# Edge stages: three one-hot chunks in one VectorE operation, and the second layer's two partial sums in one matmul of 512 columns

### What is the reference?

```python
m = x[src] * rel[edge_type]              # 256 wide, 400 relations
m = jnp.concatenate([m[:half] @ W_in, m[half:] @ W_out], 0)
agg = jax.ops.segment_sum(m * norm[dst][:, None], dst, num_segments=n)
```

### What was edited?

`HOT_ACT` goes from 2 to 1, so ScalarE makes one one-hot chunk and VectorE three; VectorE makes its three in one tensor-tensor comparison with broadcast operands, after a wait for ScalarE's chunk. In the second layer the high and low parts lie side by side, one matmul of 512 columns per tile replaces two of 256, the sum is copied out 512 wide, and the turning is done by two accumulating matmuls with the identity per half instead of one transpose. There the sums have one buffer and the turned sums another, where before each of two buffers held both.

```diff
@@ -43,7 +43,7 @@
 WIN = 80
 PAIRS = GROUPS // 2
 assert PAIRS % 2 == 0 and GROUPS_IN_RING == 4
-HOT_ACT = 2
+HOT_ACT = 1
 CLEAR_AT = 32
 WINDOWS = -(-NODES // WIN)
 ACC_W = NODES_PAD
@@ -411,17 +411,25 @@
         hot = s.sb("hot", [P, 2, RCHUNKS, GROUP * P], F32R)
         xg = s.sb("xg", [P, RING, DIM])
         rel_sb = xg[:, RING - RCHUNKS:RING, :]
-        m_hi = s.sb("m_hi", [P, 2, GROUP, DIM + 2], F32R)
-        m_lo = s.sb("m_lo", [P, 2, GROUP, DIM], F32R)
+        if first:
+            m_hi = s.sb("m_hi", [P, 2, GROUP, DIM + 2], F32R)
+            m_lo = s.sb("m_lo", [P, 2, GROUP, DIM], F32R)
+        else:
+            m_parts = s.sb("m_parts", [P, 2, GROUP, 2, DIM], F32R)
+            m_hi, m_lo = m_parts[:, :, :, 0], m_parts[:, :, :, 1]
         sel = s.sb("sel", [P, GROUPS_IN_RING, GROUP * WIN + P - WIN], F32R)
-        sums_sb = s.sb("sums_sb", [WIN, 2, DIM + 2])
+        sums_sb = s.sb("sums_sb", [WIN, 2, DIM + 2] if first else [WIN, 1, 2 * DIM])
         shifted = s.sb("shifted", [P, GROUP])
         win_base = s.sb("win_base", [P, 1])
         rg = [s.ps(f"rg{b}", [P, GROUP, DIM]) for b in range(2)]
         typ = [s.ps(f"typ{b}", [P, GROUP * P]) for b in range(2)]
         small = [s.ps(f"small{b}", [P, 512]) for b in range(2)]
-        sums = [v[:, 0:DIM + 2] for v in small]
-        sums_t = [v[:, 512 - (DC + 1) * WIN:].rearrange("p (k n) -> p k n", n=WIN) for v in small]
+        if first:
+            sums = [v[:, 0:DIM + 2] for v in small]
+            sums_t = [v[:, 512 - (DC + 1) * WIN:].rearrange("p (k n) -> p k n", n=WIN) for v in small]
+        else:
+            sums = [small[0][:]] * 2
+            sums_t = [small[1][:, 0:DC * WIN].rearrange("p (k n) -> p k n", n=WIN)] * 2
 
         def sel_at(q, t, width):
 
@@ -518,7 +526,7 @@
 
                 if q % 2 == 1:
                     act.wait_ge(summed, g // 2 + 1)
-                    act.copy(sums_sb[:, q // 2], sums[q // 2][0:WIN, :]).then_inc(sums_copied, 1)
+                    act.copy(sums_sb[:, q // 2 if first else 0], sums[q // 2][0:WIN, :]).then_inc(sums_copied, 1)
 
             def clear(c):
 
@@ -544,9 +552,10 @@
         def _(dve):
             dve.memset(rel_sb[:, FULL, :], 0.0).then_inc(rel_zero, 1)
             dve.memset(sel[:].bitcast(F32), 0.0).then_inc(filled, 1)
-            dve.memset(m_hi[:, :, :, DIM:].bitcast(F32), 0.0).then_inc(filled, 1)
-            dve.wait_ge(filled, 2)
-            dve.memset(m_hi[:, :, :, DIM:DIM + 1].bitcast(F32), 1.0).then_inc(filled, 1)
+            if first:
+                dve.memset(m_hi[:, :, :, DIM:].bitcast(F32), 0.0).then_inc(filled, 1)
+                dve.wait_ge(filled, 2)
+                dve.memset(m_hi[:, :, :, DIM:DIM + 1].bitcast(F32), 1.0).then_inc(filled, 1)
             dve.wait_ge(rel_in, 48)
             dve.tensor_copy(rel_hi[:], rel_sb).then_inc(rel_split, 1)
             dve.wait_ge(rel_split, 1)
@@ -558,12 +567,12 @@
 
             def one_hot(g, q, i):
 
-                dve.wait_ge(distances, HOT_ACT * (g + 1))
-
-                for c in range(HOT_ACT, RCHUNKS):
-                    ins = dve.tensor_scalar(hot[:, q % 2, c], typ[q % 2][:], K["type_of"][:, c:c + 1], None,
-                                            ALU.is_equal)
-                ins.then_inc(hot_done, 1)
+
+                dve.wait_ge(hot_act, g + 1)
+                rest = RCHUNKS - HOT_ACT
+                dve.tensor_tensor(hot[:, q % 2, HOT_ACT:], typ[q % 2][:].unsqueeze(1).to_broadcast([P, rest, GROUP * P]),
+                                  K["type_of"][:, HOT_ACT:].unsqueeze(2).to_broadcast([P, rest, GROUP * P]),
+                                  ALU.is_equal).then_inc(hot_done, 1)
 
             def message(g, q, i):
 
@@ -656,7 +665,7 @@
         @block.tensor
         def _(pe):
             pe.wait_ge(rel_split, 3)
-            pe.wait_ge(filled, 3)
+            pe.wait_ge(filled, 3 if first else 1)
 
             def spread_types(g, q, i):
 
@@ -671,7 +680,6 @@
             def relation_rows(g, q, i):
 
                 pe.wait_ge(hot_done, g + 1)
-                pe.wait_ge(hot_act, g + 1)
                 for t in range(GROUP):
                     for c in range(RCHUNKS):
                         for part in (rel_hi, rel_lo) if c < FULL else (rel_hi,):
@@ -688,6 +696,10 @@
                     pe.wait_ge(lo_done, g + 1)
                     for t in range(GROUP):
                         lhs = sel_at(q, t, P)
+                        if not first:
+                            ins = pe.matmul(sums[0], lhs, m_parts[:, q % 2, t].rearrange("p a d -> p (a d)"),
+                                            start=(q % 2 == 0 and t == 0), stop=(q % 2 == 1 and t == GROUP - 1))
+                            continue
                         pe.matmul(sums[q // 2][:], lhs, m_hi[:, q % 2, t, :], start=(q % 2 == 0 and t == 0), stop=False)
                         ins = pe.matmul(sums[q // 2][:, 0:DIM], lhs, m_lo[:, q % 2, t, :], start=False,
                                         stop=(q % 2 == 1 and t == GROUP - 1))
@@ -700,8 +712,14 @@
                         return
                     pe.wait_ge(sums_copied, g // 2 + 1)
                     for k in range(DC):
-                        ins = pe.transpose(sums_t[q // 2][:, k, :], sums_sb[:, q // 2, k * P:(k + 1) * P],
-                                           K["ident"][0:WIN, 0:WIN])
+                        at = slice(k * P, (k + 1) * P)
+                        if first:
+                            ins = pe.transpose(sums_t[q // 2][:, k, :], sums_sb[:, q // 2, at], K["ident"][0:WIN, 0:WIN])
+                            continue
+
+                        for part in range(2):
+                            ins = pe.matmul(sums_t[0][:, k, :], sums_sb[:, 0, part * DIM + k * P:part * DIM + (k + 1) * P],
+                                            K["ident"][0:WIN, 0:WIN], start=(part == 0), stop=(part == 1))
                     if first:
                         ins = pe.transpose(sums_t[q // 2][:, DC, :],
                                            sums_sb[:, q // 2, DIM:DIM + 1].to_broadcast([WIN, P]),
```

### What did one profiled run look like?

The page is one execution under the profiler, slowest core; times in us unless marked ns, Lnnn a source line. Parts: engine busy times, 40 slices in busy tenths (PEclk is TensorE's granted clock), DMA queues, the critical chain, the costliest instruction groups (busy, mean ns, idle before and its releaser), DMA issues. The chain is left out here.

```text
span 2851.7 us, 55511 instructions
## 1 busy us (share of the span) xinstructions
PE 2664.9 (93%) x20722; PEld 2517.0 (88%) x20722; DVE 2320.0 (81%) x3335; ACT 1876.0 (66%) x3175; POOL 1890.3 (66%) x2002
## 2 busy tenths in 40 slices
PE   4999999999999996979999999999999968859998
PEld 2999999999999996979999999999999958859998
DVE  7788888888888887968888888888888858865666
ACT  5677766666666664867766666666666646755443
POOL 4777777777777775547777777777777746632223
PEclk9999999999999998989999999999999989989999
DMA  7533333333333333443333333333333334431221
GB/s 220 187 105 106 106 106 106 106 106 106 106 106 106 106 106 91 148 139 105 105 106 106 106 106 106 106 106 106 106 106 106 106 95 129 139 124 56 66 76 64
DMA packets 163099, 313.24 MB, mean 110 GB/s; under 512 B 34062, under 2 KB 95950, under 8 KB 162870
## 3 DMA queue, kind: packets, MB, share of 16 engines
q0 software_dynamic: 79872, 218.21, 26.4%
q1 hardware_dynamic: 80832, 89.69, 9.7%
q10 hardware_dynamic: 2165, 2.26, 0.3%
HBM read 264.16 MB, written 45.88 MB: 109 GB/s over the span
## 5 line engine op out<-in xcount | busy, mean ns | idle before, releaser
L678 PE MATMUL edge_rg<-edge_rel_hi,edge_hot 128*128 128x256 f32 x6656 | 1504.4, 289 | 22.5 <-DVE edge_hot L564 4.7
L678 PE MATMUL edge_rg<-edge_rel_lo,edge_hot 128*128 128x256 f32 x4992 | 1269.4, 283 | 0.0
L678 PEld LDWEIGHTS edge_rg<-edge_rel_hi,edge_hot 128*128 128x128 f32 x6656 | 1184.9, 191 | 81.1 <-DVE edge_hot L564 64.2
L483 POOL DMA_INDIRECT edge_xg<-h,src x832 | 789.5, 949 | 266.9 <-issue 222.5
L483 POOL DMA_INDIRECT edge_xg<-emb,src x832 | 790.0, 950 | 260.4 <-issue 222.5
L678 PEld LDWEIGHTS edge_rg<-edge_rel_lo,edge_hot 128*128 128x128 f32 x4992 | 956.6, 192 | 0.1
L500 ACT CAST edge_m_hi<-edge_rg 128x1024 fp32r<-128x1024 f32 x416 | 422.9, 1017 | 490.8 <-DVE edge_rg L573 490.8
L579 DVE TENSOR_TENSOR edge_m_lo<-edge_rg,edge_m_hi 128x1024 fp32r<-128x1024 f32 x416 | 509.5, 1225 | 224.2 <-ACT edge_m_hi L500 224.2
L507 ACT ACTIVATE edge_hot<-edge_typ,minus_type 128x512 fp32r<-128x512 f32 x832 | 527.0, 685 | 166.4 <-PE edge_typ L668 164.2
L564 DVE TENSOR_SCALAR edge_hot<-edge_typ,type_of 128x512 fp32r<-128x512 f32 x832 | 582.6, 742 | 8.4 <-ACT edge_hot L507 8.4
L573 DVE TENSOR_TENSOR edge_rg<-edge_xg,edge_rg 128x1024 f32<-128x1024 f32 x416 | 510.8, 1228 | 69.1 <-DMA edge_xg<-emb,src 21.3
(11 more groups left out here) (176 smaller groups left out, 3708.1 us busy)
## 6 DMA issues: line engine op xcount, KB each, us to landing
edge_xg<-emb,src POOLq DMA_INDIRECT x832, 2.8
edge_xg<-h,src POOLq DMA_INDIRECT x832, 2.8
set_x_rows<-in_x SPq DMA_DIRECT2D x25, 256.0 KB, 3.5
emb<-set_e_rows SPq DMA_DIRECT2D x25, 256.0 KB, 2.8
emb_t<-acc SPq DMA_DIRECT2D x5, 1280.0 KB, 14.6
dense_prev<-emb_t SPq DMA_DIRECT2D x25, 256.0 KB, 2.7
h_t<-dense_work SPq DMA_DIRECT2D x25, 256.0 KB, 2.0
h<-dense_work SPq DMA_DIRECT2D x25, 256.0 KB, 2.1
```

The lines of the kernel that those rows point to most:

```text
L483: pool.indirect_dma_start(xg[:, GROUP * q + t, :], None, nodes, bass.IndirectOffsetOnAxis(ap=at, axis=0)).then_inc(gathered[q], 16)
L678: ins = pe.matmul(rg[q % 2][:, t, :], hot[:, q % 2, c, t * P:(t + 1) * P], part[:, c, :], start=(c == 0 and part is rel_hi), stop=(c == FULL))
```

### How long did it take before?

| what | value |
| --- | --- |
| time, median of 3 runs | 2850.82 us |
| the profiled execution's own time | 2853.52 us |
| its span | 2851.7 us |
| busy: TensorE matmul, VectorE, ScalarE, GpSimd | 93%, 81%, 66%, 66% |
| groups in a stretch of 600 us (from 400 us, layer 0; from 1300 us, layer 1) | 120, 121 |
| VectorE comparison, 128x512, two per group | 742 ns each |
| ScalarE distance and relu, 128x512, two each per group | 685 and 628 ns each |
| start to start of f32r matmuls of 256 columns in a row | 0.12 us |
| start of the types' matmul (512 columns) to the next | 0.28 us |
| granted TensorE clock in the edge stages | 0.99 to 1.00 |

### What was predicted before the run?

It took VectorE's ring to bound the edge stages, as long as the 4.96 us group beside a 93% busy TensorE; 0.37 us less 0.05, 0.32 times 416 groups, adds 133 us: 2985 us, between 2930 and 3035.

### What happened to the run time?

The edit cost 1.8% of the run time.

The kernel after takes 2902.05 us (median of 8 runs, 2900.28 to 2903.05), the kernel before 2850.96 us beside it: ratio 1.0177, 95% interval 1.0166 to 1.0188, so 51 us slower. The prediction was slower too, but by 134 us, with a range that began at 2930 us.

A forecast was written before the change was run, and what follows sets the result against it.

The forecast's parts named there:

- the chain in which the comparison lies: Edge stages: VectorE's message, wait for ScalarE's high part, low part, comparison, next message; 4.94 us, as long as the group.
- ScalarE's saved distance and relu: Edge stages: ScalarE loses 1.31 us per group, but has idle time before its high part and isn't in the ring.
- the operation's cost: VectorE's comparison of 1536 elements: an estimated 1.77 us, from 1.06 ns an element and 0.14 fixed; two operations take 1.40.
- The growth of the ring: VectorE's ring in the edge stages: the third chunk adds 0.37 us per group.
- less some 0.05 of waits for gathers that a longer group hides: Edge stages: hidden gather waits take some 0.05 us off the 0.37 added to the ring, leaving 0.32 per group.
- whatever lengthens the comparison lengthens the group: Edge stages: TensorE's next relation product starts 0.06 us after VectorE's comparison ends, so a longer comparison means a longer group.
- The merging: Second layer, TensorE: merging saves little; two 256-column matmuls start 0.24 us apart in all, one of 512 takes 0.28.
- each f32 matmul of the turning: Second layer, TensorE: four true f32 matmuls, if some 0.3 us each, add about 0.5 us per group, 5.3 in all.
- The other side: VectorE's one operation takes no longer than the two replaced and TensorE starts earlier: about 2840 us; faster by over 0.2%: 7%.

The follow-up runs named there:

- the second half of the change alone: Kernel before with only layer 1's 512-column matmul per tile, wide copy and four f32 matmuls of the turning, comparisons as before: 2853.80 us, ratio 1.0006.

### Why was the prediction right in direction and wrong in size?

**The main cause.** Before, a group of the edge stages was set by GpSimd, which starts one of its four gathers every 1.25 us, 5.01 us a group. VectorE's ring (message, ScalarE's high part, low part, comparison, next message) needed 4.76 us and had 0.25 us to spare. The third one-hot chunk lengthens the ring to 5.10 us, past the gathers, so only the excess is lost. From message to message a group took 4.985 us on average before and 5.10 after: 0.115 us more, 48 us over 416 groups. The number that shows it: with a quarter of the gathers left out the kernel before fell from 2851 to 2756.5 us (its ring then turned in 4.76 us), while the kernel after, with the same gathers left out, stayed at 2903.5 us.

**Right: the chain in which the comparison lies.** The prediction put the comparison in a ring of VectorE and ScalarE, and held that ScalarE's saved distance and relu bring nothing. With three chunks on VectorE and one on ScalarE, and the sums as before, the kernel took 2901.8 us, the whole loss. ScalarE went from 66% to 50% busy, and the ring grew by as much as the comparison alone (0.34 us), so the work saved on ScalarE gained nothing.

**Nearly right: the operation's cost.** It was estimated at 1.77 us; the trace shows 1.75. In the Trainium skill, "VectorE: DVE Perf Modes", section on the TRN2 errata, an f32 tensor_tensor add of N elements is put at (N+151)/0.96 ns, which is an estimate of 1.757 us for 1536. The operation here is a comparison and not an add; the trace agrees with the formula within 1% all the same. The growth of the ring was put at 0.37 us and was 0.34, 1.66 us from start to start instead of 1.32.

**Wrong, and the step that failed: "less some 0.05 of waits for gathers that a longer group hides".** The ring was read as 4.94 us and just as long as the group, because its pieces summed to the group's time. From this followed that whatever lengthens the comparison lengthens the group, which holds only beyond what the ring had to spare. But the sum held a piece that was no work: 1.49 us from the comparisons to the message, of which the comparisons need 1.32. The rest, 0.17 us there, was waiting for the gather, of which the brackets of idle time show only part (0.19 us in one row, nothing in the next), as the operation before still counts as busy. On average the wait was 0.23 us, 4.985 us from message to message less the ring's own 4.76. What a longer group could hide was 0.23 us, not 0.05. The prediction counted 0.32 us a group, 133 us in all; with 0.34 less 0.23 it is 0.115 us before rounding, 48 us over 416 groups. The two profiled executions are 48 us apart and the medians 51.

**What hid it.** GpSimd shows 66% busy, and the profile puts 0.95 us of work and 0.30 us of "issue" idle to each gather. The two together never fell below 1.24 us in any run here, so four gathers fill a group of 5.01 us wholly. The Trainium skill, "Perfetto Trace Analysis", section "GPSIMD Engine Instruction", says to time GpSimd's instructions by the spacing of their starts and not by their reported duration. The trace agrees: the gathers' 1.25 us from start to start, and not the 0.95 us shown as busy, is what set the group. It was there to be read before the prediction.

**The merging was judged too dear, and its price didn't show.** The prediction put TensorE at 5.3 us a group in layer 1, with 0.3 us for each f32 matmul of the turning. They take 0.20 (four in 0.81 us, against 0.16 for the two transposes), and TensorE needs 4.97 us. That is under the gathers' 5.01 before and the ring's 5.10 after, so the second half of the change alone left the time as it was (2853.8 us against 2852.2). With a quarter of the gathers gone its price came out: 2799.4 us with it, 2756.5 without. Some 4 us of the difference lie between the two occasions, as the kernel before took 2855.9 us beside the one and 2852.2 beside the other.

**The other side didn't come.** The prediction's way to a faster kernel, about 2840 us, would have needed the wide comparison to be no longer than the two it replaces. Even then hardly anything would have been gained: with VectorE's two chunks in one operation (1.21 us instead of 1.40) the kernel took 2855.2 us beside 2855.9, since the gathers still set the pace.

### What carries over to other kernels?

Before adding up a ring, compare each start-to-start distance with the instruction's own need (the same instruction where nothing waits behind it); a ring whose pieces sum to the period is no proof that it sets the period, as the waits are in the sum. An engine whose starts come at one fixed distance without exception is the first to suspect of setting the pace, whatever its busy share says; leaving out part of its work tests it. Its distance less the next ring's own need is what a change may add for nothing. Where three limits lie close together (here 4.76, 4.97 with the merged sums, and 5.01 us), a cost moved onto one of them shows only by its excess over the largest, and a saving on one that isn't the largest shows nothing at all.

### What did the runs show of the hardware?

- An indirect gather of 128 rows of 1 KB occupied GpSimd for 1.25 us from start to start, 0.95 of it shown as busy; the distance was never under 1.24 us in any run. In the kernel after one in four lasted 1.05 us instead of 0.95; as leaving gathers out changed nothing there, it is no cost. Early in layer 0 the same 0.10 us stood as a wait for the relation rows, so it is likely a wait later too, which is not shown.
- An f32 matmul of 80 rows by 128 with the 80x80 identity took 0.20 us, with two records each, where the transpose of the same size took 0.08.
- One comparison of 1536 elements from PSUM took 1.66 us from start to start, two of 512 took 1.32, one of 1024 about 1.14 (from the start of the message or the low part, of that size, to the next operation; 1.13 us was the least from this comparison to the message): merging two saves about 0.18 us, and the third chunk costs about 0.52.
